# Cell scan: matmuls in tiles of 128 columns, and a half's new state added up right behind the weighing of its tanh

## The chip, the cores and the metric

One core of a Trainium2 chip runs the whole program; the other cores are idle. The metric is the device time of one execution in microseconds (us), and lower is better. The engines of the core run side by side and meet at semaphores: TensorE (PE in the profile; PEld are its weight loads), VectorE (DVE), ScalarE (ACT), GpSimd (POOL) and SyncE (SP), which issues the transfers of the scan.

## What is computed

The kernel is a chain of eight residual blocks over x of shape (16, 256, 128). The change touches the first one alone, a recurrent cell that walks 256 time steps one after the other. Each of 16 batch rows has 4 blocks (of which the 2 with the largest routing logits are updated), and each block holds a 32 x 32 state S:

```
def step(S, inp):
    logits_t, k_t, v_t, beta_t, q_t = inp
    ...
    kn = k_t / (norm(k_t) + 1e-06)
    retrieved = einsum('bnij,bnj->bni', S, kn)
    delta = v_t - retrieved
    outer = delta[..., :, None] * kn[..., None, :]
    S_upd = tanh(beta_t[..., None] * S + outer)
    w = uw[..., None, None]
    S_new = (1.0 - w) * S + w * S_upd
    Sq = einsum('bnij,bj->bni', S_new, q_t)
    ...
    return (S_new, out_t)
S_final, outs = lax.scan(step, S0, (logits, k, v, beta, q))
```

Everything is in float32. kn, v, beta, w and 1 - w of all steps are worked out ahead of the scan (`cell_prepare`), and the output from Sq behind it (`cell_output`); both stay as they are.

## The kernel before

`cell_scan` holds the state in `S`, 128 partitions by 4 slabs of 128 columns. A partition is a pair of a batch row of its slab and a j; a column is a pair of a block n and an i. Slabs 0 and 1 are half 0, slabs 2 and 3 are half 1 (`half(tile, h)`, 256 columns). The two halves don't depend on each other and are worked on in turn, so a time step has two half-steps, and the scan has 512 of them. The names below are those of the inner functions; a half-step of half h is:

- `read` (PE): `S` of the half against a small matrix `lhs1` of keys and queries gives `psR`, the retrieved values and Sq.
- `take_read` (DVE): `psR` times a 0/1 `mask` goes to `dm`, beside rows of v that transfers have put there.
- `decay_state` (DVE): `decay` = S * beta.
- `change` (PE): the identity times `decay`, and onto it `lhs2` (keys) times `dm` (retrieved values and v), both in `psP`.
- tanh (ACT): `psU` = tanh(`psP`).
- `weigh` (DVE): `wt` = `psU` * w. `keep_state` (POOL): `keep` = S * (1 - w). `update` (DVE): S = `wt` + `keep`.

The order on each engine is written out by hand in the program, and each engine goes through its own list in that order. Every eight steps SP fetches new gates, keys and values into one of two buffers (`load`) and writes Sq out of `dm` (`store`). The profile writes the matrices `lhs1` as cell1s_lhs, and `dm` and `lhs2` as cell_dm and cell_lhs. A float32 matmul is two passes in the trace, so one call has two LDWEIGHTS and two MATMUL records.

Of the kernel before, what the change touches and what calls it, by code (L numbers as in the profile page):

```python
# [12 lines left out]
P = 128  # L13
# [1908 lines left out]
def cell_stage(nc, name, X, ident, a):  # L1922
# [10 lines left out]
    with nc.cleanup_on_exit(), ExitStack() as whole:  # L1933
# [4 lines left out]
        dm = out.sb("dm", [P, 2, CH, 2, 256])  # L1938
# [222 lines left out]
def cell_scan(nc, name, ident, a, knqT, lhs2, dm, kn_dram, v_dram, gate_dram, sq_dram):  # L2161
# [4 lines left out]
    ROWS, VAL, DEEP, WIDE, Q = 40, 64, 104, 72, 5  # L2166
    with nc.cleanup_on_exit(), ExitStack() as ctx:
        st = Stage(nc, ctx, name + "s")
        gate = st.sb("gate", [P, 2, CH, 4, FR])
        lhs1 = [st.sb(f"lhs1_{r}", [P, CH * 2 * ROWS + 32]) for r in range(2)]  # L2170
# [4 lines left out]
        mask = st.sb("mask", [ROWS, 256])  # L2175
        own = st.sb("own", [P, 4])
        psR = [st.ps(f"psR{h}", [P, 512]) for h in range(2)]
        psP = [st.ps(f"psP{h}", [P, 512]) for h in range(2)]
# [10 lines left out]
        pre_ready = [st.sem(f"pre_ready{h}") for h in range(2)]  # L2189
        u_ready = [st.sem(f"u_ready{h}") for h in range(2)]  # L2190
# [7 lines left out]
        with nc.Block() as block:  # L2198

            @block.sync  # L2200
            def _(sp):
                def load(k):
# [10 lines left out]
                    for x in range(2):  # L2213
                        for b in range(4):
                            src = kn_dram[steps, x:4:2, :, b, :].rearrange("s h n j -> n s h j")
                            for side in range(2):
                                row = side * VAL + x * 20 + b * Q
                                sp.dma_start(lhs2[row:row + BL, r, :, :, b * NS:(b + 1) * NS], src)\
                                    .then_inc(rows_in[r], 16)
                        for n in range(BL):  # L2220
                            row, col = VAL + x * 20 + n, x * 128 + n * NS
# [4 lines left out]
                def store(k, n):  # L2226
# [3 lines left out]
                    for x in range(2):  # L2230
                        for h in range(2):
                            row = x * 20 + BL
                            sp.dma_start(sq_dram[2 * h + x, :, k * CH:k * CH + n],
                                         dm[row:row + 3 * Q + 1:Q, r, 0:n, h, x * 128:(x + 1) * 128])\
                                .then_inc(sq_out[r], 16)
# [47 lines left out]
            def _(dve):  # L2283
# [10 lines left out]
                def take_read(t, h):  # L2294
# [4 lines left out]
                    v.tensor_tensor(dm[0:ROWS, k % 2, s, h], psR[h][0:ROWS, 0:256], mask[:], ALU.mult)\  # L2299
# [28 lines left out]
                weigh(T - 1, 1)  # L2328
                take_read(T, 0)
                update(T - 1, 1)  # L2330
# [3 lines left out]
            def _(act):  # L2334
                for t in range(T):
                    for h in range(2):
                        act.wait_ge(pre_ready[h], t + 1)
                        nc.scalar.activation(psU[h][:, 0:256], psP[h][:, 0:256], ACT.Tanh).then_inc(u_ready[h], 1)  # L2338

            @block.tensor  # L2340
            def _(pe):
                def read(t, h):
# [3 lines left out]
                    at = s * 80 + h * ROWS  # L2346
                    nc.tensor.matmul(psR[h][0:WIDE, 0:256], lhs1[k % 2][:, at:at + WIDE],  # L2347
                                     half(S, h).rearrange("p q f -> p (q f)"), start=True, stop=True)\
# [240 lines left out]
```

## Time and profile before

| | |
|---|---|
| median of 3 runs | 3681.97 us (3681.46 to 3689.34) |
| the profiled execution's own time | 3684.76 us |
| its span, first to last instruction | 3682.6 us |
| mean granted TensorE clock, whole span | 0.799 |
| PE busy, whole span | 2585.1 us (70%) |
| DVE busy, whole span | 1986.5 us (54%) |
| POOL busy, whole span | 1113.3 us (30%) |
| ACT busy, whole span | 1080.3 us (29%) |

The span begins and ends with instructions of the program; what lies around it is 2.2 us. The shares are means over stages that are limited by different things, so they say little on the scan. There the views to read are the groups of its lines, and the rows in order of time, where one half-step after the other repeats the same pattern. In such a row the number at the front is the start, the second the duration, and square brackets hold the idle time of the engine before it and who ended it.

### The profile page before, as it was taken

What the parts mean: (1) busy time and instruction counts of PE and PEld (TensorE: products, weight loads), DVE (VectorE), ACT (ScalarE), POOL (GpSimd) and SP (SyncE); (2) the same over time, 40 slices, a digit from 0 to 9 for tenths busy, and PEclk for the clock granted to TensorE, in tenths of its full rate; (3) what the DMA queues carried; (4) which work ended last, traced back from release to release, by engine and by line L of the source; (5) the groups of instructions that cost most, each with busy time, mean ns of one, the idle gap of its engine ahead of it and who ended that gap; (6) DMA issues with size and microseconds to landing.
All of it is one profiled execution on the core that took longest, in us unless ns stands there. A gap on an engine that the chain in (4) does not pass through costs nothing. (4 is left out here: it accounts for less than half of the span.)

```text
span 3682.6 us, 52617 instructions
## 1 busy us (share of the span) xinstructions
PE 2585.1 (70%) x18246; PEld 1759.9 (48%) x18246; DVE 1986.5 (54%) x4350; ACT 1080.3 (29%) x1867; POOL 1113.3 (30%) x1833
## 2 busy tenths in 40 slices
PE   5588888888885679999966499604766577504766
PEld 2344444444443446666544377304655255204655
DVE  5577777777775356666333556392111476392111
ACT  4111111111112335555423256201111266201111
POOL 1334334333332311111012400103443554103443
PEclk9899999999996879999988689655555599755555
DMA  2434333333321000000000000102332100103332
GB/s 82 95 82 82 82 82 82 82 82 82 81 57 36 9 1 2 2 2 2 2 6 12 6 3 4 47 0 66 66 67 43 36 4 4 47 0 66 66 68 41
DMA packets 228844, 154.68 MB, mean 42 GB/s; under 512 B 119164, under 2 KB 218772, under 8 KB 224532
## 3 DMA queue, kind: packets, MB, share of 16 engines
q1 hardware_dynamic: 203286, 135.06, 16.3%
q0 software_dynamic: 16896, 12.60, 2.5%
q10 hardware_dynamic: 8448, 4.20, 0.4%
q8 instruction: 131, 2.15, 0.2%
q14 instruction: 83, 0.68, 0.1%
HBM read 127.57 MB, written 23.21 MB: 41 GB/s over the span
## 5 line engine op out<-in xcount | busy, mean ns | idle before, releaser
L2266 POOL TENSOR_TENSOR cell1s_keep<-cell1s_S,cell1s_gate 128x256 f32<-128x256 f32 x512 | 315.3, 616 | 617.7 <-DVE cell1s_decay L2291 617.7
L2359 PE MATMUL cell1s_psP<-cell_dm,cell_lhs 104*128 104x256 f32 x1024 | 358.2, 431 | 200.5 <-DVE cell_dm L2299 193.6
L2338 ACT ACTIVATE cell1s_psU<-cell1s_psP 128x256 f32<-128x256 f32 x512 | 188.4, 368 | 838.4 <-PE cell1s_psP L2359 838.4
L2359 PEld LDWEIGHTS cell1s_psP<-cell_dm,cell_lhs 104*128 104x128 f32 x1024 | 152.9, 188 | 405.5 <-DVE cell_dm L2299 371.8
L2305 DVE TENSOR_TENSOR cell1s_wt<-cell1s_psU,cell1s_gate 128x256 f32<-128x256 f32 x512 | 217.4, 425 | 215.2 <-ACT cell1s_psU L2338 215.2
L2347 PE MATMUL cell1s_psR<-cell1s_S,cell1s_lhs 128*72 128x256 f32 x1028 | 308.4, 381 | 15.7 <-POOL cell1s_lhs L2259 14.4
L2354 PE MATMUL cell1s_psP<-cell1s_decay,ident 128*128 128x256 f32 x1024 | 305.4, 380 | 8.3 <-DVE cell1s_decay L2291 8.3
L782 DVE TENSOR_REDUCE cluster_nmax<-cluster_psQ 128x2 f32<-128x512 f32 x256 | 165.0, 687 | 160.4 <-PE cluster_psQ L973 159.5
L2291 DVE TENSOR_TENSOR cell1s_decay<-cell1s_S,cell1s_gate 128x256 f32<-128x256 f32 x512 | 217.4, 425 | 32.9 <-DMA cell1s_gate<-cell_gate 13.0
L2354 PEld LDWEIGHTS cell1s_psP<-cell1s_decay,ident 128*128 128x128 f32 x1024 | 188.9, 188 | 65.9 <-DVE cell1s_decay L2291 14.6
L2299 DVE TENSOR_TENSOR cell_dm<-cell1s_psR,cell1s_mask 40x256 f32<-40x256 f32 x514 | 208.4, 405 | 1.0 <-PE cell1s_psR L2347 0.9
L2312 DVE TENSOR_TENSOR cell1s_S<-cell1s_wt,cell1s_keep 128x256 f32<-128x256 f32 x512 | 208.1, 407 | 0.0
L732 POOL TENSOR_TENSOR cluster_slots<-cluster_ce,cluster_crec 128x512 f32<-128x512 f32 x64 | 67.0, 1048 | 390.0 <-DVE cluster_crec L776 389.9
L2347 PEld LDWEIGHTS cell1s_psR<-cell1s_S,cell1s_lhs 128*72 128x72 f32 x1028 | 146.6, 143 | 69.5 <-POOL cell1s_lhs L2259 14.7
L557 DVE TENSOR_SCALAR moe6e_y<-moe6e_psY,moe_wgt 128x128 f32<-128x128 f32 x48 | 16.8, 350 | 278.3 <-PE moe6e_psY L585 278.3
L557 DVE TENSOR_SCALAR moe8e_y<-moe8e_psY,moe_wgt 128x128 f32<-128x128 f32 x48 | 16.8, 350 | 278.3 <-PE moe8e_psY L585 278.3
L1614 DVE TENSOR_REDUCE causal_nmax<-causal_psQ 128x2 f32<-128x512 f32 (+1 forms) x192 | 123.6, 685 | 72.9 <-PE causal_psQ L1767 70.5
L576 PE MATMUL moe6e_psH<-moe6e_xgT,moe6e_w 128*128 128x128 f32 x384 | 99.4, 440 | 90.5 <-ACT moe6e_xgT L539 90.5
L576 PE MATMUL moe8e_psH<-moe8e_xgT,moe8e_w 128*128 128x128 f32 x384 | 99.4, 440 | 90.4 <-ACT moe8e_xgT L539 90.4
L871 ACT ACTIVATE cluster_prob<-cluster_psK 128x1024 f32<-128x1024 f32 x128 | 131.0, 1023 | 101.3 <-PE cluster_psK L987 101.3
L987 PE MATMUL cluster_psK<-cluster_strips 41*128 41x256 f32 x1024 | 148.1, 409 | 4.2 <-ACT cluster_prob L871 2.5
L973 PE MATMUL cluster_psQ<-cluster_strips 40*128 40x256 f32 x1024 | 137.4, 387 | 3.6 <-DVE cluster_nmax L782 2.1
(477 smaller groups left out, 5541.2 us busy)
## 6 DMA issues: line engine op xcount, KB each, us to landing
cell1s_gate<-cell_gate SPq DMA_DIRECT2D x128, 544.0 KB, 8.6
moe6e_w<-in_m_w SPq DMA_DIRECT2D x48, 256.0 KB, 2.7
moe8e_w<-in_m_w SPq DMA_DIRECT2D x48, 256.0 KB, 2.7
cell_lhs<-cell_kn SPq DMA_DIRECT2D x512, 8.0 KB
cell_dm<-cell_v SPq DMA_DIRECT2D x256, 8.0 KB
moe6e_w<-in_m_w SPq DMA_DIRECT2D x48, 64.0 KB, 2.5
moe8e_w<-in_m_w SPq DMA_DIRECT2D x48, 64.0 KB, 2.5
cell_v<-cell1p_raw SPq DMA_DIRECT2D x8, 256.0 KB, 2.5
```

The source lines that it names most:

```text
L576: last = nc.tensor.matmul(psH[:, q % 2, s], w1[:, q, s], xgT[:, q], start=True, stop=True)
L782: v.tensor_reduce(nmax[:, i % 2, :, b, n], psQ[:, b].rearrange("p (t k) -> p t k", t=2), AX, ALU.max, negate=True).then_inc(max_ready, 1)
L987: last = mm(psK[:, r, t * 2 * P:(t + 1) * 2 * P], strips[rows, i % STRIPS, 1, n, t * P:(t + 1) * P], strips[rows, i % STRIPS, 0, n], start ...
L2266: g.tensor_tensor(half(keep, h).rearrange("p q (n i) -> p q n i", n=BL), half(S, h).rearrange("p q (n i) -> p q n i", n=BL), om.unsqueeze( ...
L2291: v.tensor_tensor(half(decay, h), half(S, h), gate[:, r, t % CH, 2 * h:2 * h + 2, 0:BL * NS], ALU.mult).then_inc(decay_ready[h], 1)
L2299: v.tensor_tensor(dm[0:ROWS, k % 2, s, h], psR[h][0:ROWS, 0:256], mask[:], ALU.mult)\
L2305: v.tensor_tensor(half(wt, h).rearrange("p q (n i) -> p q n i", n=BL), psU[h][:, 0:256].rearrange("p (q n i) -> p q n i", q=2, n=BL), w.un ...
L2312: v.tensor_tensor(half(S, h), half(wt, h), half(keep, h), ALU.add).then_inc(s_ready[h], 1)
L2338: nc.scalar.activation(psU[h][:, 0:256], psP[h][:, 0:256], ACT.Tanh).then_inc(u_ready[h], 1)
L2347: nc.tensor.matmul(psR[h][0:WIDE, 0:256], lhs1[k % 2][:, at:at + WIDE], half(S, h).rearrange("p q f -> p (q f)"), start=True, stop=True)\
L2354: nc.tensor.matmul(psP[h][:, 0:256], ident[:], half(decay, h).rearrange("p q f -> p (q f)"), start=True, stop=False)
L2359: nc.tensor.matmul(psP[h][:, 0:256], lhs2[0:DEEP, k % 2, s, h], dm[0:DEEP, k % 2, s, h], start=False, stop=True).then_inc(pre_ready[h], 1)
```

## The change

The names are those of `cell_scan`; its lines in the new program are one or more further down.

- Each matmul over 256 columns becomes two over 128. The two of `read` write to rows 0 to 31 and 32 to 63 of `psR`, with 32 columns of weights each. The identity's two write to two banks of `psP`.
- The product with `dm`, one matmul of 104 rows before, becomes four of 32 rows: first the two of the v rows (64 to 95 and 96 to 127), which need no `dm_ready`, and then, behind a new semaphore `v_added` that the second of them raises on PE itself, the two of the rows of `take_read` (0 to 31 and 32 to 63).
- `dm`, `mask` and `psR` are laid out so that `take_read` covers 64 x 128 in place of 40 x 256. Nothing is added to the transfers: same number, same bytes.
- tanh reads `psP` out of two banks, same size.
- DVE's order is changed: `update` of a half stands right behind its `weigh`, ahead of the other half's `take_read`, and `decay_state` of the half just updated stands behind that `take_read`.

```diff
-                    v.tensor_tensor(dm[0:ROWS, k % 2, s, h], psR[h][0:ROWS, 0:256], mask[:], ALU.mult)\
+                    v.tensor_tensor(dm[0:2 * STRIP, k % 2, s, h], psR[h][0:2 * STRIP, 0:P], mask[:], ALU.mult)\
...
+                decay_state(0, 0)
                 for t in range(T):
-                    decay_state(t, 0)
                     if t:
                         weigh(t - 1, 1)
+                        update(t - 1, 1)
                     take_read(t, 0)
-                    if t:
-                        update(t - 1, 1)
                     decay_state(t, 1)
                     weigh(t, 0)
+                    update(t, 0)
                     take_read(t, 1)
-                    update(t, 0)
+                    if t + 1 < T:
+                        decay_state(t + 1, 0)
...
-                    nc.tensor.matmul(psR[h][0:WIDE, 0:256], lhs1[k % 2][:, at:at + WIDE],
-                                     half(S, h).rearrange("p q f -> p (q f)"), start=True, stop=True)\
-                        .then_inc(r_ready[h], 1)
+                    for x in range(2):
+                        at = s * 4 * PART + (2 * h + x) * PART
+                        last = nc.tensor.matmul(psR[h][x * STRIP:(x + 1) * STRIP, 0:P],
+                                                lhs1[k % 2][:, at:at + STRIP], S[:, 2 * h + x],
+                                                start=True, stop=True)
+                    last.then_inc(r_ready[h], 1)
 
                 def change(t, h):
                     k, s = t // CH, t % CH
                     pe.wait_ge(decay_ready[h], t + 1)
-                    nc.tensor.matmul(psP[h][:, 0:256], ident[:], half(decay, h).rearrange("p q f -> p (q f)"),
-                                     start=True, stop=False)
+                    for x in range(2):
+                        nc.tensor.matmul(psP[h][:, x, 0:P], ident[:], decay[:, 2 * h + x], start=True, stop=False)
                     if s == 0 and h == 0:
                         pe.wait_ge(rows_in[k % 2], 16 * ROW_DMAS * (k // 2 + 1))
-                    pe.wait_ge(dm_ready[h], t + 1)
-                    nc.tensor.matmul(psP[h][:, 0:256], lhs2[0:DEEP, k % 2, s, h], dm[0:DEEP, k % 2, s, h],
-                                     start=False, stop=True).then_inc(pre_ready[h], 1)
+                    for side in (VAL, 0):
+                        if side == 0:
+                            pe.wait_ge(dm_ready[h], t + 1)
+                            pe.wait_ge(v_added[h], t + 1)
+                        for x in range(2):
+                            rows = slice(side + x * STRIP, side + (x + 1) * STRIP)
+                            last = nc.tensor.matmul(psP[h][:, x, 0:P], lhs2[rows, k % 2, s, h],
+                                                    dm[rows, k % 2, s, h], start=False, stop=side == 0)
+                        last.then_inc(v_added[h] if side else pre_ready[h], 1)
```

This is DVE's list before, somewhere in the middle of the scan, from one `update` on (psU0 and psR0 belong to half 0, psU1 and psR1 to half 1):

```order
L2312 TENSOR_TENSOR cell1s_S<-cell1s_wt,cell1s_keep 128x256
L2291 TENSOR_TENSOR cell1s_decay<-cell1s_S,cell1s_gate 128x256
L2305 TENSOR_TENSOR cell1s_wt<-cell1s_psU0,cell1s_gate 128x256
L2299 TENSOR_TENSOR cell1_dm<-cell1s_psR1,cell1s_mask 40x256
L2312 TENSOR_TENSOR cell1s_S<-cell1s_wt,cell1s_keep 128x256
L2291 TENSOR_TENSOR cell1s_decay<-cell1s_S,cell1s_gate 128x256
L2305 TENSOR_TENSOR cell1s_wt<-cell1s_psU1,cell1s_gate 128x256
```

The same place now:

```order
L2292 TENSOR_TENSOR cell1s_decay<-cell1s_S,cell1s_gate 128x256
L2306 TENSOR_TENSOR cell1s_wt<-cell1s_psU0,cell1s_gate 128x256
L2313 TENSOR_TENSOR cell1s_S<-cell1s_wt,cell1s_keep 128x256
L2300 TENSOR_TENSOR cell1_dm<-cell1s_psR1,cell1s_mask 64x128
L2292 TENSOR_TENSOR cell1s_decay<-cell1s_S,cell1s_gate 128x256
L2306 TENSOR_TENSOR cell1s_wt<-cell1s_psU1,cell1s_gate 128x256
```

Before, the other half's take (out of psR1) stood right behind the weighing of psU0; now the sum of half 0 stands between the two.

PE's list before, for half 1 and half 0 of a step and the next:

```order
L2347 MATMUL cell1s_psR1<-cell1s_S,cell1s_lhs1_1 72x256
L2354 MATMUL cell1s_psP1<-cell1s_decay,ident 128x256
L2359 MATMUL cell1s_psP1<-cell1_dm,cell1_lhs2 128x256
L2347 MATMUL cell1s_psR0<-cell1s_S,cell1s_lhs1_1 72x256
L2354 MATMUL cell1s_psP0<-cell1s_decay,ident 128x256
L2359 MATMUL cell1s_psP0<-cell1_dm,cell1_lhs2 128x256
```

And now:

```order
L2351 MATMUL cell1s_psR1<-cell1s_S,cell1s_lhs1_1 32x128 x2
L2360 MATMUL cell1s_psP1<-cell1s_decay,ident 128x128 x2
L2369 MATMUL cell1s_psP1<-cell1_dm,cell1_lhs2 128x128 x4
L2351 MATMUL cell1s_psR0<-cell1s_S,cell1s_lhs1_1 32x128 x2
L2360 MATMUL cell1s_psP0<-cell1s_decay,ident 128x128 x2
L2369 MATMUL cell1s_psP0<-cell1_dm,cell1_lhs2 128x128 x4
```

The order of the kinds is the same; three matmuls of a half-step have become eight, and the last two of the four onto `psP` are those that wait for the take.

## Rows read from the trace of the kernel before

**Rows 1.** The page: span, and two groups of the scan (busy, mean ns | idle before).

```profile
span 3682.6 us, 52617 instructions
...
L2359 PE MATMUL cell1s_psP<-cell_dm,cell_lhs 104*128 104x256 f32 x1024 | 358.2, 431 | 200.5 <-DVE cell_dm L2299 193.6
...
L2305 DVE TENSOR_TENSOR cell1s_wt<-cell1s_psU,cell1s_gate 128x256 f32<-128x256 f32 x512 | 217.4, 425 | 215.2 <-ACT cell1s_psU L2338 215.2
```

**Rows 2.** One line's instructions, `weigh`: ns min/median/max, first and last start.

```profile
L2305 DVE TENSOR_TENSOR cell1s_wt<-cell1s_psU,cell1s_gate x512: 423/425/426, 125.9 to 1119.9; 128x256 f32<-128x256 f32 x171
```

**Rows 3.** Timeline of one half-step in the scan (start us, us).

```profile
704.04 0.42 DVE L2305 TENSOR_TENSOR cell1s_wt<-cell1s_psU,cell1s_gate 128x256 f32<-128x256 f32 x1 [0.40 <-ACT cell1s_psU L2338]
...
704.38 0.41 DVE L2299 TENSOR_TENSOR cell_dm<-cell1s_psR,cell1s_mask 40x256 f32<-40x256 f32 x1
704.72 0.41 DVE L2312 TENSOR_TENSOR cell1s_S<-cell1s_wt,cell1s_keep 128x256 f32<-128x256 f32 x1
704.84 0.30 PEld L2359 LDWEIGHTS cell1s_psP<-cell_dm,cell_lhs 104*128 104x128 f32 x2 [0.78 <-DVE cell_dm L2299]
704.84 0.70 PE L2359 MATMUL cell1s_psP<-cell_dm,cell_lhs 104*128 104x256 f32 x2 [0.37 <-DVE cell_dm L2299]
705.15 0.42 DVE L2291 TENSOR_TENSOR cell1s_decay<-cell1s_S,cell1s_gate 128x256 f32<-128x256 f32 x1
...
705.58 0.37 ACT L2338 ACTIVATE cell1s_psU<-cell1s_psP 128x256 f32<-128x256 f32 x1 [1.57 <-PE cell1s_psP L2359]
...
705.66 0.61 POOL L2266 TENSOR_TENSOR cell1s_keep<-cell1s_S,cell1s_gate 128x256 f32<-128x256 f32 x1 [1.00 <-DVE cell1s_decay L2291]
...
705.98 0.42 DVE L2305 TENSOR_TENSOR cell1s_wt<-cell1s_psU,cell1s_gate 128x256 f32<-128x256 f32 x1 [0.40 <-ACT cell1s_psU L2338]
```

**Rows 4.** Groups by form, DVE, another stage (2100 to 2340 us).

```profile
L1185 DVE TENSOR_TENSOR rows_slots<-rows_psA,rows_bqkv 128x256 f32<-128x256 f32 x31 | 12.9, 416 | 8.1 <-PE rows_psA L1305 8.1
L1206 DVE TENSOR_TENSOR rows_o<-rows_psF,rows_inv 128x128 f32<-128x128 f32 x32 | 9.3, 291 | 1.1
L1188 DVE TENSOR_TENSOR rows_values<-rows_psA,rows_bqkv 128x128 f32<-128x128 f32 x31 | 8.7, 279 | 0.0
```

**Rows 5.** Timeline of the same stage: matmuls of 16 and 17 rows in 32-row strips.

```profile
2249.96 0.19 PEld L1345 LDWEIGHTS rows_psQ<-rows_strips 16*128 16x128 f32 x2 [0.36 <-DVE rows_nmax L1197]
2249.96 0.38 PE L1345 MATMUL rows_psQ<-rows_strips 16*128 16x128 f32 x2
...
2249.98 0.38 PE L1355 MATMUL rows_psK<-rows_strips 17*128 17x128 f32 x2
...
2250.18 0.28 PE L1345 MATMUL rows_psQ<-rows_strips 16*128 16x128 f32 x2
```

**Rows 6.** Timeline of PE a little later: three changes of the matmuls' shape.

```profile
2250.86 0.28 PE L1355 MATMUL rows_psK<-rows_strips 17*128 17x128 f32 x2
2251.07 0.66 PE L1313 MATMUL rows_psL<-ident,rows_slots 128*128 128x128 f32 x4
2251.56 0.38 PE L1383 MATMUL rows_psF<-ident,rows_o 128*128 128x128 f32 x2
2251.87 1.08 PE L1366 MATMUL rows_psO<-rows_prob,rows_values 128*32 128x128 f32 x32
2252.88 0.38 PE L1345 MATMUL rows_psQ<-rows_strips 16*128 16x128 f32 x2
```

**Rows 7.** Stretches: PE busy first, PEclk third from the end; then two groups of matmuls.

```profile
400.00:1000.00 600.00, 482.59 (x1854) 293.01 (x1854) 464.16 (x1236) 113.71 (x309) 238.92 (x464) 1.00 0.39 81
...
3040.00:3080.00 40.00, 32.25 (x704) 21.87 (x700) 28.96 (x65) 26.68 (x34) 23.06 (x54) 0.96 0.01 4
2520.00:2680.00 160.00, 112.86 (x437) 95.81 (x437) 22.63 (x47) 28.28 (x55) 72.15 (x113) 0.50 0.34 69
...
L576 PE MATMUL moe6e_psH<-moe6e_xgT,moe6e_w 128*128 128x128 f32 x384 | 99.4, 440 | 90.5 <-ACT moe6e_xgT L539 90.5
...
L281 PE MATMUL ffn_psZ<-ffn_w,ffn_yT 128*128 128x128 f32 x512 | 61.4, 278 | 12.5 <-ACT ffn_yT L259 12.5
```

More of the change, by code:

```diff
@@ L1937, in cell_stage @@
         lhs2 = out.sb("lhs2", [P, 2, CH, 2, P])
-        dm = out.sb("dm", [P, 2, CH, 2, 256])
+        dm = out.sb("dm", [P, 2, CH, 2, P])
         cell_prepare(nc, name, X, ident, a, sm, knqT, lhs2, dm, kn_dram, v_dram, gate_dram)
@@ L2169, in cell_scan @@
         gate = st.sb("gate", [P, 2, CH, 4, FR])
-        lhs1 = [st.sb(f"lhs1_{r}", [P, CH * 2 * ROWS + 32]) for r in range(2)]
+        lhs1 = [st.sb(f"lhs1_{r}", [P, CH * 4 * PART + 12]) for r in range(2)]
         S = st.sb("S", [P, 4, BL * NS])
@@ L2174, in cell_scan @@
         wt = st.sb("wt", [P, 4, BL * NS])
-        mask = st.sb("mask", [ROWS, 256])
+        mask = st.sb("mask", [2 * STRIP, P])
         own = st.sb("own", [P, 4])
         psR = [st.ps(f"psR{h}", [P, 512]) for h in range(2)]
-        psP = [st.ps(f"psP{h}", [P, 512]) for h in range(2)]
+        psP = [st.ps(f"psP{h}", [P, 2, 512]) for h in range(2)]
         psU = [st.ps(f"psU{h}", [P, 512]) for h in range(2)]
@@ L2189, in cell_scan @@
         pre_ready = [st.sem(f"pre_ready{h}") for h in range(2)]
+        v_added = [st.sem(f"v_added{h}") for h in range(2)]
         u_ready = [st.sem(f"u_ready{h}") for h in range(2)]
@@ L2216, in load @@
                             for side in range(2):
-                                row = side * VAL + x * 20 + b * Q
+                                row = side * VAL + x * STRIP + b * Q
                                 sp.dma_start(lhs2[row:row + BL, r, :, :, b * NS:(b + 1) * NS], src)\
@@ L2220, in load @@
                         for n in range(BL):
-                            row, col = VAL + x * 20 + n, x * 128 + n * NS
+                            row, col = VAL + x * STRIP + n, n * NS
                             sp.dma_start(dm[row:row + 3 * Q + 1:Q, r, :, :, col:col + NS],
@@ L2231, in store @@
                         for h in range(2):
-                            row = x * 20 + BL
+                            row = x * STRIP + BL
                             sp.dma_start(sq_dram[2 * h + x, :, k * CH:k * CH + n],
-                                         dm[row:row + 3 * Q + 1:Q, r, 0:n, h, x * 128:(x + 1) * 128])\
+                                         dm[row:row + 3 * Q + 1:Q, r, 0:n, h])\
                                 .then_inc(sq_out[r], 16)
@@ L2316, in _ @@
                 dve.wait_ge(loaded, 32)
+                decay_state(0, 0)
                 for t in range(T):
-                    decay_state(t, 0)
                     if t:
                         weigh(t - 1, 1)
+                        update(t - 1, 1)
                     take_read(t, 0)
-                    if t:
-                        update(t - 1, 1)
                     decay_state(t, 1)
                     weigh(t, 0)
+                    update(t, 0)
                     take_read(t, 1)
-                    update(t, 0)
+                    if t + 1 < T:
+                        decay_state(t + 1, 0)
                 weigh(T - 1, 1)
+                update(T - 1, 1)
                 take_read(T, 0)
-                update(T - 1, 1)
                 take_read(T, 1)
@@ L2483, in lay_cell @@
     a["a_lower"] = rows(np.tril(np.ones((4, 4), np.float32), -1))
-    mask = np.zeros((2, 4, 5, 2, 4, 32), np.float32)
-    for x in range(2):
-        for n in range(4):
-            mask[x, :, n, x, n] = 1
-        mask[x, :, 4, x] = 1
-    a["a_mask"] = mask.reshape(40, 256)
+    mask = np.zeros((2, 32, 128), np.float32)
+    mask[:, :20] = np.tile(np.concatenate([np.kron(np.eye(4), np.ones((1, 32))), np.ones((1, 128))]), (4, 1))
+    a["a_mask"] = mask.reshape(64, 128)
     a["a_own"] = np.repeat(np.eye(4, dtype=np.float32), 32, axis=0)
```

6 lines of the change are left out of this document (3 added, 3 removed).

## The prediction

> **What bounds the kernel now.** I read the page first. It gives the span and, by lines, what each engine waits for; in the scan the vector engine's only idle time of size is 215 us ahead of `weigh`, for the tanh, and PE idles 200 us ahead of the product with `dm`, for the take [rows 1]. The two engines wait for each other, so the scan is a latency chain and no engine is full. The line of `weigh` then gives the length: 512 of them from 125.9 to 1119.9 us, 994.0 / 511 = 1.945 us a half-step [rows 2]. The scan is 27% of the span, and the change touches nothing else; every 0.01 us of a half-step is worth 5.1 us.
>
> The timeline shows which chain it is [rows 3]. Count from W = 704.04, where a `weigh` begins. The other half's `take_read` begins at W + 0.34: the vector engine starts an independent instruction some 0.08 us before the one ahead of it ends. The take lasts 0.405 and ends at W + 0.75. PE starts the product with `dm` at W + 0.80, and its last pass ends 0.70 later, at W + 1.50. The tanh starts 0.04 later, lasts 0.37, and `weigh` of that half begins at W + 1.94, where the pattern repeats. So a half-step is
>
> 0.34 (weigh to take) + 0.41 (take) + 0.05 + 0.70 (product) + 0.04 + 0.37 (tanh) + 0.03 = 1.94 us.
>
> Everything else hides in it. `update` and `decay_state` fill the time in which the vector engine would wait for the tanh anyway, and still leave 0.40 us idle. The read and the identity product run on PE behind the product with `dm`; `keep_state` on POOL (0.61) starts when `decay_state` ends and is needed more than one half-step later. All durations are from the one profiled execution.
>
> **The new order on the vector engine.** `update` now stands between `weigh` and the other half's take, that is, on the chain. It reads what `weigh` has just written, so it can't begin early: it waits for `weigh` to end and for its semaphore. The only row of such a handoff on this engine is `update` to `decay_state`, which also reads the result just written: 704.72 to 705.15 with a duration of 0.41, so 0.02 behind its end; the step from the take's end to PE is 0.04 to 0.05, the widest such gap in these rows [rows 3]. `weigh` is 0.425 long and I take 0.04 for the handoff, so `update` begins at W + 0.465. From `update` to the take is an independent step, priced like take to `update` before, 0.34 less rounding: 0.33. The take thus begins at W + 0.795, not at W + 0.34: **+0.46 us**. Moving `decay_state` behind the take costs nothing: it ends at about W + 1.41, PE needs it only behind the read of that half (W + 1.9, below), and POOL's `keep_state` then runs to W + 2.05, with the `update` that wants it at W + 2.5. Had the update not depended on `weigh`, this term would be 0.33; that is its lower bound.
>
> **The narrower take.** 64 x 128 in place of 40 x 256. No row has this form. In another stage the same kind of instruction out of PSUM takes 416 ns for 256 columns and 279 to 291 for 128 [rows 4], a difference of 125 to 137 ns. I take **-0.13 us** (405 to 275 ns). That the number of partitions rises I take as free, since the 40-row take (405) costs hardly less than 128 rows (416).
>
> **The product with `dm` in strips.** What is left behind the take is two matmuls of 32 rows and 128 columns on different strips of rows, two passes each. The nearest rows are those of a stage that works in 32-row strips [rows 5]. There LDWEIGHTS and matmuls start together at 2249.96 behind a wait; the first passes end 0.38 later, and the second passes run from 2250.18 for 0.28, that is, end 0.50 after the start. Four strips do this at once (L1355 starts 0.02 behind L1345 and keeps step), so two strips don't queue for each other either. Before it was 0.70; now 0.50: **-0.20 us**. The bounds: were the strips to run one after the other, two more passes of 0.11 would follow, 0.72, no gain. Were the weights loaded ahead of the wait, the exposed 0.11 would go, 0.39. In the trace the LDWEIGHTS of this product starts with the take's end and not ahead of it, with 0.78 idle before it [rows 3], so I take 0.50.
>
> **Sum of the chain.** +0.46 - 0.13 - 0.20 = +0.13 us; 1.94 becomes 2.07. The tanh over two banks has the same elements and is taken at 0.37.
>
> **Does PE keep up?** Its list of a half-step is longer: product with `dm`, read, identity, v rows, then the wait for its own `v_added`. Going round, with the start of the product at 0: its second passes start at 0.22 [rows 5]. From the start of the last pass of one shape to the first weights of the next shape the trace has 0.21 (2250.86 to 2251.07) [rows 6]; a pass streams 0.11 of that, so a change of shape leaves a gap of some 0.10. The read begins at 0.43. Its form, 128 rows and 32 columns of weights, stands in L1366: 32 passes, four abreast, in 1.08, so 0.05 + 8 x 0.107 + 0.17; with two rounds the last pass starts at 0.16, and the identity 0.21 later, at 0.80. Four passes of the identity's form take 0.66, of which the last starts at 0.38 [rows 6]; the v rows begin at 1.39 and end 0.50 later, at 1.89. With 0.05 for the semaphore the next product could start at **1.94**. That is 0.13 less than the chain needs, so PE isn't the bound, but its cover is thin: the terms rest on three gaps and a handoff to itself that no row shows. The Trainium skill (TensorEngine Tiling, Key Properties) says that a change of tiling mode drains TensorE; this speaks against a kernel that goes through three modes in each half-step. The rows above show the cost to be 0.10 and not a whole drain, and a gap of the whole 0.17 that follows the last streamed column in place of 0.10 would make PE's round 1.94 + 3 x 0.07 = 2.15, 41 us more than my sum; this is where the third case below begins.
>
> **Total.** 512 x 0.13 = 66.6, say 66 us. 3684.8 (the profiled execution's own time) + 66 = 3750.8. That execution was 2.8 us above the median of the runs, so against the median it is 3748.
>
> **Other cases.** A measurement of this kernel tells apart about 0.2%, 7.4 us.
>
> 1. *The chain as summed*, PE behind it: 2.05 to 2.09 a half-step, +57 to +77 us. Chance 0.56.
> 2. *Strips in series*: the two row strips don't overlap. Then the chain is 2.07 + 0.22 = 2.29, and PE's round, with the v rows and the product 0.22 longer each and the read some 0.2, is 2.6: (2.6 - 1.94) x 512 = +338 us, 4020. Against it: the strips in rows 5 keep step. Chance 0.05.
> 3. *PE is the bound*: the strips overlap, but the changes of shape or the wait for `v_added` cost more than in rows 6. With 0.07 to 0.11 more at each of three changes the round is 2.15 to 2.27: +107 to +169 us, 3789 to 3851. For it: the matmuls that I price have no waits between them. Chance 0.17.
> 4. *Weights ahead of the wait*: the product is 0.39, the chain 2.07 - 0.11 = 1.96, +10 us, 3692; with the take at 0.26 it is no change. For it speaks only that PE loads weights early elsewhere: LDWEIGHTS of the read in the scan overlap the product ahead of them. The Trainium skill (TensorE: Matmul & The Clock Gate, Step-by-step: what each phase is for) says that PE pulls LDWEIGHTS ahead of matmuls in flight; whether past a semaphore it doesn't need, rows 3 answer with no. Chance 0.09, half of it within 0.2%.
> 5. *Faster*: the product's tail must be shorter than 0.70 - 0.46 + 0.13 = 0.37 for the new kernel to win at all. The mechanism would be that both weights lie ready and only one pass is left to see: 0.28, as one pass of this form has [rows 5]. The chain is then 1.85: -46 us, 3636. Against it: the hi and lo passes of one strip start 0.11 or more apart in all rows. Chance 0.06.
> 6. *The clock falls.* The scan runs at a granted clock of 1.00, the upper of the two levels (2.4 GHz), with PE busy 80%; a stage with strips, gaps of a microsecond and PE busy 81% has 0.96, and one at 71% has 0.50 [rows 7]. After the change PE's records cover more of the time, its streamed columns fewer. At 0.50 a matmul of 128 x 128 has 440 ns against 278 at full clock; with that factor of 1.58 PE's round is 3.07, +579 us. Chance 0.07.
>
> **How the numbers follow.** The likeliest is case 1, 3748. Cases 2, 5 and 6 together are 0.18 and stay outside; the range takes in 4 and 3, from 3688 to 3845. Faster by over 0.2%: case 5, 0.06. Within 0.2%: half of case 4 and a little for a handoff cheaper than priced, 0.06. Slower by over 0.2%: the rest, 0.88.
>
> **What the profile after would show.** `weigh` starts 2.07 us apart, 512 of them in some 1058 us. On the vector engine the take starts 0.79 to 0.80 behind `weigh`, lasts 0.27 to 0.28, and the idle time ahead of `weigh` grows from 0.40 to about 0.65, still ended by the tanh. PE's first weights of the last pair start 0.05 behind the take, and its last pass ends 0.50 behind that. All other stages keep their times. I am wrong if PE's product starts later than the take's end plus 0.05 (case 3: the wait is then ended by PE's own v rows), if the pair takes 0.39 or 0.72, or if the update starts less than 0.4 behind `weigh`.

## The result, and the profile after

The changed kernel is slower by a fifth: 4439.65 us (median of 4 runs, 4434.98 to 4441.57) against 3681.87, a ratio of 1.205 with a 95% interval of 1.203 to 1.207. The forecast was 3748, range 3688 to 3845. Of the cases named, it is the sixth, the clock, which had a chance of 0.07.

The page after shows it in two lines of its second part. Each digit of PEclk is the granted TensorE clock in a fortieth of the span:

```profile
span 4432.8 us, 63345 instructions
...
PE   4899999999999999866999966597147748740776
...
PEclk8555555555555555577999988698555558955555
```

Slices 2 to 17, all of the scan, stand at 0.5. In the kernel before, the scan had 1.00 [rows 7]. PE is busy for nine tenths of the time and more, and yet has the lower of its two levels, 1.2 GHz. The stretches (PE busy first, PEclk third from the end) say so in numbers, from the first half-steps on:

```profile
126.00:130.00 4.00, 3.84 (x22) 2.58 (x20) 1.73 (x6) 0.37 (x1) 1.09 (x3) 0.50 1.04 218
...
126.00:1860.00 1734.00, 1653.16 (x8146) 1094.13 (x8144) 699.71 (x2038) 187.31 (x509) 391.29 (x757) 0.50 0.22 45
```

Both kernels enter the scan at 0.50, after a stretch in which PE mostly waited. In the kernel before the clock was back up after a few microseconds of scan; in the changed one it never rises. The same stretch of the kernel before, and the next:

```profile
126.00:130.00 4.00, 4.00 (x11) 2.52 (x11) 2.96 (x8) 0.37 (x1) 0.93 (x2) 0.50 1.01 209
130.00:134.00 4.00, 3.25 (x13) 1.97 (x12) 2.70 (x8) 0.74 (x2) 1.54 (x3) 0.96 1.03 209
```

The line of `weigh`, as in [rows 2], and two groups of the page, as in [rows 1]:

```profile
L2306 DVE TENSOR_TENSOR cell1s_wt<-cell1s_psU,cell1s_gate x512: 424/425/426, 124.9 to 1865.7; 128x256 f32<-128x256 f32 x171
```

```profile
L2369 PE MATMUL cell1s_psP<-cell_dm,cell_lhs 32*128 32x128 f32 x4096 | 815.6, 493 | 88.2 <-PE cell1s_psP L2369 81.3
...
L2306 DVE TENSOR_TENSOR cell1s_wt<-cell1s_psU,cell1s_gate 128x256 f32<-128x256 f32 x512 | 217.7, 425 | 1031.0 <-ACT cell1s_psU L2340 1031.0
...
L2300 DVE TENSOR_TENSOR cell_dm<-cell1s_psR,cell1s_mask 64x128 f32<-64x128 f32 x514 | 141.3, 275 | 0.7 <-PE cell1s_psR L2351 0.7
```

A half-step is (1865.7 - 124.9) / 511 = 3.407 us, where it was 1.945. From the first `weigh` to the last the scan takes 1740.8 us where it took 994.0, and that is 747 of the 750 us between the two profiled executions. The idle time of the vector engine ahead of `weigh` went from 215 to 1031 us. The timeline of one half-step, to be held against [rows 3]:

```profile
703.57 0.64 PE L2351 MATMUL cell1s_psR<-cell1s_S,cell1s_lhs 128*32 128x128 f32 x4
703.67 0.37 ACT L2340 ACTIVATE cell1s_psU<-cell1s_psP 128x256 f32<-128x256 f32 x1 [3.04 <-PE cell1s_psP L2369]
704.08 0.43 DVE L2306 TENSOR_TENSOR cell1s_wt<-cell1s_psU,cell1s_gate 128x256 f32<-128x256 f32 x1 [2.00 <-ACT cell1s_psU L2340]
...
704.14 1.22 PE L2360 MATMUL cell1s_psP<-cell1s_decay,ident 128*128 128x128 f32 x4
704.54 0.42 DVE L2313 TENSOR_TENSOR cell1s_S<-cell1s_wt,cell1s_keep 128x256 f32<-128x256 f32 x1
704.88 0.28 DVE L2300 TENSOR_TENSOR cell_dm<-cell1s_psR,cell1s_mask 64x128 f32<-64x128 f32 x1
705.08 0.41 DVE L2292 TENSOR_TENSOR cell1s_decay<-cell1s_S,cell1s_gate 128x256 f32<-128x256 f32 x1
...
705.29 0.80 PE L2369 MATMUL cell1s_psP<-cell_dm,cell_lhs 32*128 32x128 f32 x4
...
706.22 0.53 PEld L2369 LDWEIGHTS cell1s_psP<-cell_dm,cell_lhs 32*128 32x128 f32 x4 [0.42 <-issue]
706.25 0.79 PE L2369 MATMUL cell1s_psP<-cell_dm,cell_lhs 32*128 32x128 f32 x4 [0.16 <-PE cell1s_psP L2369]
```

The vector engine does just what was forecast: the update starts 0.46 behind `weigh`, the take 0.34 behind that and lasts 0.275. But the take ends at 705.16, and the product that waits for it starts at 706.22: when the take ends, PE is still at the identity, the v rows are yet to come, and the wait is ended by PE itself. PE goes round with 0.16 us of idle time, the handoff to itself: read 0.57 (703.57 to 704.14), identity 1.15, v rows 0.96 with the handoff, product 0.72, 3.40 in all, from start to start. So PE is the bound, at half clock.

### The profile page after: what moved, and what is told of

Its sections match the earlier page's. It is cut to its first block and busy times, and to the rows that moved or that the text cites. A ratio compares the mean times of both kernels' runs of the same rounds, so it can differ in the third digit from the quotient of the medians.

```text
span 4432.8 us, 63345 instructions
## 1 busy us (share of the span) xinstructions
PE 3447.5 (78%) x23370; PEld 2373.7 (54%) x23370; DVE 1921.2 (43%) x4350; ACT 1080.9 (24%) x1867; POOL 1109.7 (25%) x1833
## 5 line engine op out<-in xcount | busy, mean ns | idle before, releaser
L2369 PE MATMUL cell1s_psP<-cell_dm,cell_lhs 32*128 32x128 f32 x4096 | 815.6, 493 | 88.2 <-PE cell1s_psP L2369 81.3
L2369 PEld LDWEIGHTS cell1s_psP<-cell_dm,cell_lhs 32*128 32x128 f32 x4096 | 528.9, 306 | 339.1 <-issue 331.9
L2360 PE MATMUL cell1s_psP<-cell1s_decay,ident 128*128 128x128 f32 x2048 | 626.4, 462 | 8.5 <-DVE cell1s_decay L2292 8.5
L2360 PEld LDWEIGHTS cell1s_psP<-cell1s_decay,ident 128*128 128x128 f32 x2048 | 475.6, 323 | 205.2 <-issue 196.2
L2351 PE MATMUL cell1s_psR<-cell1s_S,cell1s_lhs 128*32 128x128 f32 x2056 | 329.9, 421 | 14.5 <-POOL cell1s_lhs L2260 13.6
L2313 DVE TENSOR_TENSOR cell1s_S<-cell1s_wt,cell1s_keep 128x256 f32<-128x256 f32 x512 | 217.5, 425 | 17.6
L2351 PEld LDWEIGHTS cell1s_psR<-cell1s_S,cell1s_lhs 128*32 128x32 f32 x2056 | 96.5, 140 | 130.1 <-issue 116.3
L2300 DVE TENSOR_TENSOR cell_dm<-cell1s_psR,cell1s_mask 64x128 f32<-64x128 f32 x514 | 141.3, 275 | 0.7 <-PE cell1s_psR L2351 0.7
L576 PEld LDWEIGHTS moe8e_psH<-moe8e_xgT,moe8e_w 128*128 128x128 f32 x384 | 85.5, 328 | 104.2 <-ACT moe8e_xgT L539 65.3
L576 PEld LDWEIGHTS moe6e_psH<-moe6e_xgT,moe6e_w 128*128 128x128 f32 x384 | 85.5, 328 | 104.0 <-ACT moe6e_xgT L539 65.4
```

The lines of the kernel that those rows point to most:

```text
L576: last = nc.tensor.matmul(psH[:, q % 2, s], w1[:, q, s], xgT[:, q], start=True, stop=True)
L2300: v.tensor_tensor(dm[0:2 * STRIP, k % 2, s, h], psR[h][0:2 * STRIP, 0:P], mask[:], ALU.mult)\
L2313: v.tensor_tensor(half(S, h), half(wt, h), half(keep, h), ALU.add).then_inc(s_ready[h], 1)
L2351: last = nc.tensor.matmul(psR[h][x * STRIP:(x + 1) * STRIP, 0:P], lhs1[k % 2][:, at:at + STRIP], S[:, 2 * h + x], start=True, stop=True)
L2360: nc.tensor.matmul(psP[h][:, x, 0:P], ident[:], decay[:, 2 * h + x], start=True, stop=False)
L2369: last = nc.tensor.matmul(psP[h][:, x, 0:P], lhs2[rows, k % 2, s, h], dm[rows, k % 2, s, h], start=False, stop=side == 0)
```

## Experiments

The kernel before was run beside each set; its median there was 3686 to 3692 us. "Half-step" is worked out from the first and last start of `weigh`, the clock is that of a stretch in the middle of the scan.

| kernel | row tiles | half-step, us | clock | time, us |
|---|---|---|---|---|
| before | no | 1.945 | 1.00 | 3682 |
| changed | yes | 3.407 | 0.50 | 4440 |
| e1_order_alone | no | 2.504 | 0.91 | 3971 |
| e2_tiles_alone | yes | 3.413 | 0.50 | 4431 |
| e3_identity_twice | yes | 4.267 | 0.50 | 4874 |
| e4_warm_start | yes | 3.388 | 0.50 | 4440 |
| e5_read_tiles | no | 2.286 | 1.00 | 3864 |
| e6_row_strips | yes | 3.593 | 0.50 | 4528 |
| e7_no_tiling | no | 2.287 | 1.00 | 3857 |
| e8_no_tiling_old_order | no | 1.823 | 1.00 | 3621 |
| e9_four_strips | yes | 3.461 | 0.50 | 4459 |
| e10_no_v_rows | yes | 2.454 | 0.50 | 3947 |
| e11_64_row_tiles | yes | 4.213 | 0.50 | 4848 |
| e12_identity_six | yes | 4.291 | 1.00 | 4892 |
| e13_added_strips | yes, as extra work | 3.607 | 0.50 | 4538 |
| e14_read_tiles_old_order | no | 1.824 | 1.00 | 3626 |

### Which part brings the clock down: order or tiles

**e1_order_alone.** The kernel before, with the changed list of the vector engine:

```diff
...
                     if t:
                         weigh(t - 1, 1)
+                        update(t - 1, 1)
                     take_read(t, 0)
-                    if t:
-                        update(t - 1, 1)
...
```

> The kernel before with the new order of the vector engine alone: matmuls over 256 columns as before, update right behind weigh. The main theory says that the changed kernel lost its time because TensorE's granted clock never rose from 0.50 in the scan, which follows from its tiles, and that the order costs only what was summed for it: 0.46 us a half-step with the clock at 1.00, so 2.40 us a half-step and 3682 + 235 = about 3917 us. The rival, that the order is what keeps the clock down (PE waits longer between its matmuls), expects a granted clock of 0.50 here too and some 2.9 to 3.0 us a half-step, 4180 to 4230 us.

3970.92 us (3964.48 to 3980.0), ratio 1.078 (1.075 to 1.081). The timeline, and a stretch:

```profile
700.43 0.42 DVE L2305 TENSOR_TENSOR cell1s_wt<-cell1s_psU,cell1s_gate 128x256 f32<-128x256 f32 x1 [0.86 <-ACT cell1s_psU L2339]
700.89 0.42 DVE L2312 TENSOR_TENSOR cell1s_S<-cell1s_wt,cell1s_keep 128x256 f32<-128x256 f32 x1
701.23 0.41 DVE L2299 TENSOR_TENSOR cell_dm<-cell1s_psR,cell1s_mask 40x256 f32<-40x256 f32 x1
...
701.70 0.70 PE L2360 MATMUL cell1s_psP<-cell_dm,cell_lhs 104*128 104x256 f32 x2 [0.84 <-DVE cell_dm L2299]
...
702.83 0.42 DVE L2305 TENSOR_TENSOR cell1s_wt<-cell1s_psU,cell1s_gate 128x256 f32<-128x256 f32 x1 [0.86 <-ACT cell1s_psU L2339]
```

```profile
400.00:800.00 400.00, 282.77 (x958) 172.04 (x958) 240.85 (x640) 58.51 (x159) 123.50 (x240) 0.91 0.31 63
```

At full clock a half-step is 2.40 (700.43 to 702.83), to the hundredth what was summed: the order alone costs 0.46. The other 0.10 of the mean of 2.504 are 54 us that no term held: the clock is 0.91 on average, since it falls for a while and comes back (0.50 from 414 to 416 us, 1.00 from 418 on), and while it is down PE's own work takes longer. The order doesn't hold the clock down, but with it PE idles 0.84 us ahead of each product, and the clock isn't steady any more.

**e2_tiles_alone.** The changed kernel with the vector engine's list of before (the whole change of that list, reversed).

> The changed kernel with the vector engine's old order: tiles of 128 columns alone. Main theory: at a granted clock of 0.50 PE's own round is the bound at 3.41 us a half-step, the vector engine idles 2.00 us in each, so its order doesn't matter: 4440 us within 0.5%, clock 0.50. Rival (the order is to blame): the clock rises to 1.00 and the time is near or below 3682 us, since the chain is then 1.94 - 0.13 - 0.20 = 1.61 us and PE's round 1.94 us.

4431.01 us (4428.36 to 4432.52), 0.2% under the changed kernel, clock 0.50. The tiles alone make the whole loss, and with PE as the bound the order costs next to nothing.

**e4_warm_start.** Full-array matmuls once, ahead of the scan's first product:

```diff
+                        if t == 0:
+                            for n in range(48):
+                                nc.tensor.matmul(psR[1][:, 256:384], ident[:], decay[:, 0], start=True, stop=True)
```

> The changed kernel with 48 float32 matmuls of the identity, 128 columns each, once, right ahead of the scan's first product (into a free part of a PSUM bank; 96 passes, 10 to 20 us). They should raise the granted clock to 1.00 before the scan proper. If the changed kernel only fails to raise the clock but would keep it, the scan then runs as was predicted, 2.07 us a half-step, about 3765 us. If it can't keep it either, the clock falls back to 0.50 after some microseconds and the time is 4440 us plus the burst, 4445 to 4465 us.

4440.2 us, just under the 4445 to 4465 that were expected for a clock that falls again. This is the run in which the forecast can be seen and its end too. The stretches are the burst, the scan's start, the fall, and later:

```profile
130.00:138.00 8.00, 8.00 (x73) 8.00 (x71) 0.00 (x0) 0.00 (x0) 0.00 (x0) 0.98 0.63 118
138.00:154.00 16.00, 14.63 (x127) 9.69 (x125) 9.62 (x28) 2.73 (x8) 4.98 (x10) 1.00 0.05 8
154.00:158.00 4.00, 3.84 (x23) 2.67 (x20) 2.03 (x6) 0.58 (x2) 1.21 (x3) 0.53 0.00 0
200.00:400.00 200.00, 190.62 (x941) 126.13 (x940) 80.49 (x235) 21.71 (x59) 45.44 (x89) 0.50 0.19 39
```

While the clock is at 1.00, a half-step looks like this (the first row is the product of the half-step before, which is released by PE itself):

```profile
138.84 0.49 PE L2372 MATMUL cell1s_psP<-cell_dm,cell_lhs 32*128 32x128 f32 x4 [0.16 <-PE cell1s_psP L2372]
...
140.90 0.49 PE L2372 MATMUL cell1s_psP<-cell_dm,cell_lhs 32*128 32x128 f32 x4 [0.16 <-DVE cell_dm L2300]
...
141.32 0.41 PE L2351 MATMUL cell1s_psR<-cell1s_S,cell1s_lhs 128*32 128x128 f32 x4
...
141.66 0.71 PE L2360 MATMUL cell1s_psP<-cell1s_decay,ident 128*128 128x128 f32 x4
...
141.84 0.42 DVE L2306 TENSOR_TENSOR cell1s_wt<-cell1s_psU,cell1s_gate 128x256 f32<-128x256 f32 x1 [0.66 <-ACT cell1s_psU L2340]
...
142.30 0.49 PE L2372 MATMUL cell1s_psP<-cell_dm,cell_lhs 32*128 32x128 f32 x4
142.64 0.27 DVE L2300 TENSOR_TENSOR cell_dm<-cell1s_psR,cell1s_mask 64x128 f32<-64x128 f32 x1
...
142.97 0.38 PE L2372 MATMUL cell1s_psP<-cell_dm,cell_lhs 32*128 32x128 f32 x2 [0.17 <-DVE cell_dm L2300]
```

Product to product is 142.97 - 140.90 = 2.07 us, the forecast half-step. The product in strips takes 0.49 (0.50 forecast), the take starts 0.80 behind `weigh`, the idle time ahead of `weigh` is 0.66 (0.65), and the wait for the product is ended by the take. The chain was right; it lives for some 16 us, and then the clock falls and stays down.

### Which tiles, and whether it is their presence

**e3_identity_twice.** More full-array work:

```diff
-                    for x in range(2):
-                        nc.tensor.matmul(psP[h][:, x, 0:P], ident[:], decay[:, 2 * h + x], start=True, stop=False)
+                    for again in range(2):
+                        for x in range(2):
+                            nc.tensor.matmul(psP[h][:, x, 0:P], ident[:], decay[:, 2 * h + x], start=True,
+                                             stop=again == 0)
```

> The changed kernel with more work on TensorE: the identity's pair of matmuls is issued twice in each half-step, the second pair overwriting the first, so the result is the same. If the clock stays down because PE streams too little through the array in a half-step, the added full-array matmuls raise it to 1.00, and more work is faster: PE's round 1.94 + 0.43 = 2.37 us a half-step, 3684 + 512 x 0.43 = about 3905 us. If the strips themselves or the changes of shape keep the clock down, it stays at 0.50 and the round grows by the pair, 0.85 us: 4.26 us a half-step, about 4875 us.

4873.96 us, clock 0.50: a second pair isn't enough. The pair costs 4.267 - 3.407 = 0.86 us, which also confirms that PE's round is the bound.

**e5_read_tiles**, **e6_row_strips**, **e7_no_tiling** and **e8_no_tiling_old_order** take the tiles apart. The product without row tiles (e5, e7, e8); `lhs2` has a copy for each slab, with zeros in the other slab's rows:

```diff
-                    for side in (VAL, 0):
...
+                    pe.wait_ge(dm_ready[h], t + 1)
+                    for x in range(2):
+                        last = nc.tensor.matmul(psP[h][:, x, 0:P], lhs2[:, k % 2, x, s, h],
+                                                dm[:, k % 2, s, h], start=False, stop=True)
+                    last.then_inc(pre_ready[h], 1)
```

The read without column tiles (e6, e7, e8); `lhs1` is laid out with zeros between the slabs' weights:

```diff
-                        at = s * 4 * PART + (2 * h + x) * PART
-                        last = nc.tensor.matmul(psR[h][x * STRIP:(x + 1) * STRIP, 0:P],
-                                                lhs1[k % 2][:, at:at + STRIP], S[:, 2 * h + x],
-                                                start=True, stop=True)
+                        at = s * 384 + h * 192 + x * 64
+                        last = nc.tensor.matmul(psR[h][0:72, 0:P], lhs1[k % 2][:, at:at + 72],
+                                                S[:, 2 * h + x], start=x == 0, stop=x == 1)
```

> The changed kernel with only the read in column tiles (two tiles of 128 rows and 32 columns). The product with dm is done without row strips: for each slab one matmul over all 128 rows of dm, with a copy of lhs2 that has zeros in the other slab's rows, so the v rows need no pass of their own and no v_added. Theory 1, the row strips (4 of 8 matmuls, and the extra pass over the v rows) keep the granted clock down: here it is 1.00 and a half-step 1.94 + 0.46 - 0.13 = 2.27 us, since the product takes 0.70 again; about 3855 us. Theory 2, the column tiles of the read do: clock 0.50, PE's round at half clock about 0.57 + 1.15 + 1.1 = 2.8 us or the chain at half clock, 2.27 + 0.6, so 2.85 us, about 4150 us.

> The changed kernel with only the product with dm in row strips, v rows first, as changed. The read is done without column tiles: two matmuls of 128 rows and 72 columns that add up in psR, with zeros in lhs1 where the other slab's rows are. Theory 1 (row strips): the clock stays at 0.50 and PE's round is a little longer than the changed kernel's 3.41 us, 0.4 more for the read, so 3.7 to 3.8 us a half-step, about 4600 us. Theory 2 (column tiles): the clock is 1.00 and the half-step 2.07 to 2.1 us, about 3755 us. Were it neither alone but the sum of all, both this and the run with read tiles would have the clock at 1.00.

> Neither row strips nor column tiles, but still matmuls of 128 columns, the take of 64 x 128 and the new order: the read as in the run with row strips alone, the product as in the run with read tiles alone. Both theories expect the clock at 1.00 and 1.94 + 0.46 - 0.13 = 2.27 us a half-step, 3855 us. A third theory, that short matmuls of 128 columns by themselves keep the clock down (more weights loaded per streamed column), expects 0.50 here too and some 2.9 us a half-step.

> As the run without tiling, with the vector engine's old order. If the order costs 0.46 us a half-step and the narrow take gives 0.13, and nothing else of the change is worth having, this is 1.94 - 0.13 = 1.81 us a half-step with the clock at 1.00: 3682 - 512 x 0.13 = about 3615 us, faster than the kernel before by 1.8%. The rival, that the narrow take is not on the chain or is eaten up by twice as many weight loads on PE (8 passes each, exposed 0.1 us more in the read), expects 3670 to 3690 us.

e5 3863.61 us, e6 4527.96, e7 3857.16, e8 3621.43. The row strips are the cause and the column tiles are not; matmuls of 128 columns by themselves aren't either. (e6 has 3.593 us a half-step where 3.7 to 3.8 was expected: against the changed kernel its read costs 0.19 more and not 0.4.) The stretches of e5 and e6:

```profile
400.00:1000.00 600.00, 444.92 (x3153) 311.46 (x3152) 360.83 (x1050) 96.78 (x263) 202.97 (x394) 1.00 0.33 67
```

```profile
400.00:1000.00 600.00, 573.48 (x2675) 454.18 (x2674) 229.68 (x668) 61.46 (x167) 129.30 (x252) 0.50 0.23 46
```

Here the busy share misleads: PE is busy 74% at the upper level and 96% at the lower. e5 and e7 have 2.29, the summed 2.27 and 0.02. e8 is the part of the change that was worth having, the narrow take (with matmuls of 128 columns over the whole array):

```profile
700.89 0.42 DVE L2307 TENSOR_TENSOR cell1s_wt<-cell1s_psU,cell1s_gate 128x256 f32<-128x256 f32 x1 [0.41 <-ACT cell1s_psU L2340]
...
701.23 0.27 DVE L2301 TENSOR_TENSOR cell_dm<-cell1s_psR,cell1s_mask 64x128 f32<-64x128 f32 x1
701.43 0.41 DVE L2314 TENSOR_TENSOR cell1s_S<-cell1s_wt,cell1s_keep 128x256 f32<-128x256 f32 x1
...
701.56 0.71 PE L2364 MATMUL cell1s_psP<-cell_dm,cell_lhs 128*128 128x128 f32 x4 [0.22 <-DVE cell_dm L2301]
```

It is faster than both kernels: ratio to the kernel before 0.982 (0.9805 to 0.9836), a small gain but clear of noise, and 1.823 us a half-step where 1.81 was summed.

**e9_four_strips**, **e10_no_v_rows**, **e11_64_row_tiles.** e9 sets two matmuls `ident[rows]` times `ident[rows]` on the two free strips beside each pair. e10 leaves out the v rows (v is not added):

```diff
-                    for side in (VAL, 0):
-                        if side == 0:
-                            pe.wait_ge(dm_ready[h], t + 1)
-                            pe.wait_ge(v_added[h], t + 1)
+                    for side in (0,):
+                        pe.wait_ge(dm_ready[h], t + 1)
```

e11 uses tiles of 64 rows:

```diff
-                            rows = slice(side + x * STRIP, side + (x + 1) * STRIP)
-                            last = nc.tensor.matmul(psP[h][:, x, 0:P], lhs2[rows, k % 2, s, h],
+                            rows = slice(side, side + VAL)
+                            last = nc.tensor.matmul(psP[h][:, x, 0:P], lhs2[rows, k % 2, x, s, h],
```

> The changed kernel with two more strip matmuls issued ahead of each pair of them, on the two row strips that the pair leaves free (identity rows times identity rows, into columns of PSUM that nothing reads; the result is the same). Four strips then run abreast in both products, as in the other stage's rows that were the basis of the strips' price. Theory 1a, the pairs leave half of the array's rows without work and that holds the clock down: the clock rises to 1.00 and a half-step is 2.07 to 2.1 us, 3750 to 3770 us. Theory 1b, strips hold it down however many run abreast (or the handoffs between the passes do): 0.50, PE's round 3.41 us or a little more, 4440 to 4500 us.

> The changed kernel with the pair of strip matmuls of the v rows and its wait for v_added left out: v is not added, so the state is another one, the instructions of all other parts are the same. If PE's round at half clock is the bound as read from the trace, it loses the 0.93 us of that pair: 2.48 us a half-step with the clock at 0.50, unless the chain at half clock (2.07 and about 0.35 for the product) is close behind it: 2.48, about 3965 us. If half as many strip matmuls let the clock rise, it is 2.07 us, 3750 us.

> The changed kernel with row tiles of 64 rows in place of strips of 32: v rows 64 to 127 first, then rows 0 to 63, each pair of matmuls one behind the other on the same rows (a copy of lhs2 with zeros in the other slab's rows). The product behind the take then takes 0.70 in place of 0.50. If row tiles of any height keep the clock at 0.50, PE's round is 3.41 + 2 x 0.43 = 4.2 to 4.3 us, about 4860 us. If only the 32-row strips do (the one at a time counts as little as it fills), the clock is 1.00 and PE's round 1.94 + 2 x 0.21 = 2.37 us, the chain 2.27: 2.37, about 3905 us.

e9 4459.2 us, e10 3946.74, e11 4847.83, all at 0.50. Four strips abreast take hardly longer than two (3.461 against 3.407), but the clock doesn't follow. Without the v rows and their handoff the round is 2.454 (2.48 forecast) and the clock still down, so it isn't the handoff. Nor is it idle time between matmuls, since PE's records leave none here:

```profile
400.00:1000.00 600.00, 600.00 (x2934) 396.62 (x2935) 336.25 (x980) 89.79 (x244) 188.79 (x367) 0.50 0.33 67
```

Taller tiles (e11) don't help.

**e12_identity_six** issues the identity's pair six times (`range(6)` and `stop=again < 5` in the diff of e3). **e13_added_strips** is e5 and:

```diff
+                    for x in range(2):
+                        rows = slice(VAL + x * STRIP, VAL + (x + 1) * STRIP)
+                        spare = psU[h] if x else psR[1 - h]
+                        nc.tensor.matmul(spare[:, 256:384], ident[rows], ident[rows], start=True, stop=True)
                     pe.wait_ge(dm_ready[h], t + 1)
```

**e14_read_tiles_old_order** is e5 with the vector engine's old list.

> The changed kernel with the identity's pair issued six times in each half-step, each pair overwriting the one before, so the result is the same. If row tiles hold the clock down by their presence, it stays at 0.50 and PE's round is 3.41 + 5 x 0.85 = 7.66 us, about 6620 us. If full-array work can outweigh them, the clock is 1.00 and the round 1.94 + 5 x 0.43 = 4.07 us, about 4775 us.

> The kernel of the run with only the read in tiles (clock 1.00, 2.28 us a half-step), with one pair of 32-row strip matmuls added ahead of the wait for the take, of identity rows, into columns of PSUM that nothing reads. PE is idle 0.58 us there and the pair with its changes of shape takes about 0.53, so on the chain it costs nothing. If row tiles hold the clock down by their presence, it falls to 0.50 and the half-step becomes PE's round at half clock, some 3.4 to 3.6 us, 4430 to 4540 us. If what counts is how much TensorE does, more work can't lower the clock: 1.00 and 3860 to 3880 us.

> The run without tiling in the old order (3621 us), with the read in two column tiles instead. The chain is the same 1.81 us and PE has less to do, so the time is the same within 0.3% if the chain is all that counts, 3615 to 3630 us. If the shorter round of PE lets the clock fall at times, it is slower.

e12 4891.66 us, e13 4538.5, e14 3625.57 (ratio 0.982, 0.979 to 0.986). The stretches from 400 to 1000 us of e12 and of e13:

```profile
400.00:1000.00 600.00, 577.73 (x5041) 493.47 (x5041) 192.43 (x560) 51.55 (x140) 108.33 (x211) 1.00 0.19 38
```

```profile
400.00:1000.00 600.00, 600.00 (x2664) 424.28 (x2664) 228.23 (x664) 61.31 (x167) 128.25 (x250) 0.50 0.22 46
```

e13 and e5 are the sharpest pair of the set: e13 is e5 with nothing but two added strip matmuls a half-step (and the changes of shape to them and back), in time in which PE was idle, as this row of e5 shows:

```profile
701.05 0.71 PE L2365 MATMUL cell1s_psP<-cell_dm,cell_lhs 128*128 128x128 f32 x4 [0.58 <-DVE cell_dm L2300]
```

They take its clock from 1.00 to 0.50 and cost 675 us. "How much TensorE does" can't explain that. Changes of shape as such don't either: the read in column tiles of e14 has two in each half-step of 1.82 us, at 1.00, and e6, with the strips' two in 3.59 us, is at 0.50. What no run tells apart is the strip matmuls from the changes into and out of row tiles, and none adds a full-array pair in the strips' place in e5. e12 shows the other side: the strips don't forbid the upper level, six pairs of full-array matmuls beside them bring it back. Each of the 20 added passes takes (4.29 - 2.03) / 20 = 0.113 us, with the 2.03 of the section below; at 4.29 us a half-step it is dearer than the 4.07 expected, and of no use. e14 shows column tiles to be neither harm nor gain.

## Why the prediction was wrong

- *The chain now, and the order's price.* Right: 0.46 us, seen at full clock in e1 (2.40) and in e4 (0.80 from `weigh` to the take).
- *The narrower take.* Right: 275 ns against 275; e8 has its 0.12 a half-step, with matmuls of 128 columns and nothing else of the change.
- *The product in strips.* Right at full clock: 0.49 against 0.50 (e4). Two strips, and four, do run abreast (e9).
- *PE's round.* Forecast 1.94 at full clock. Read from e4: product to read 0.42, read to identity 0.34, identity to v rows 0.64, v rows 0.49, and a handoff to itself that the rows put at 0.13 (to the weights) to 0.16 (to the matmul) at either clock, and not at 0.05; some 2.03 in all. The gap of 0.10 at a change of shape was right; the identity's four passes take 0.71 and not the 0.66 of [rows 6]. The cover was thinner than said, 0.02 to 0.05 and not 0.13, and still enough at full clock.
- *The clock.* This is the step that failed. The sum took the granted clock of 1.00 as a property of the stage, and case 6 weighed its fall by PE's busy share and by another stage's strips at 0.96 [rows 7], with a chance of 0.07. The changed kernel is busy 95% of the scan and is at 0.50. Three things were passed over. The scan begins at 0.50 in both kernels, so the question was not only whether the level would be kept but whether it would be reached; e4 shows that it is not kept either. The stages with strips [rows 5, 7] carry eight and more passes of them in a row, and those of the stage at 0.96 are in bf16, as the row below shows; neither was evidence for pairs of float32 strips among full-array matmuls. And the strips' own effect could not be read from any row of before. The text noted that the streamed columns would be fewer, and gave it little weight.
- *The price of a low clock.* 3.07 us a half-step was worked out from the ratio of two matmuls' durations, 1.58, and from a round of 1.94. It was 3.41: that is 1.68 times the 2.03 of full clock. Part of a record's duration scales less than the spacing of passes does: an added pass costs 0.113 at full clock (e12) and 0.86 / 4 = 0.215 at half (e3), a ratio of 1.9. By an estimate from the 2.07 of e4's few half-steps, a scan wholly at 1.00 would lose the 66 us of the sum; the clock adds the other 690.
- *The range.* Case 3 as worked out goes to 3851, and the range that was to take it in stops at 3845. The outcome lies far outside both.

A row of the stage at 0.96 in the kernel before:

```profile
3052.28 0.28 PE L1757 MATMUL causal_psQ<-causal_strips 24*128 24x256 bf16 x2 [1.00 <-DVE causal_nmax L1614]
```

The Trainium skill (TensorE: Matmul & The Clock Gate, What's actually happening) says that the lower rate is the default and that activity releases it. The trace agrees on the default: both kernels come out of a wait at 0.50. PE's activity in the changed scan, 96% busy by its records in the first stretch above, didn't release it; with full-array matmuls added to the same list it was released (e12).

What stays open: why row tiles bring the clock down here. Their height (e11), their number abreast (e9), and the handoff (e10) were each varied and none brings the clock back; yet the other stage [rows 5] holds 1.00 in the kernel before with strips of 16 and 17 rows, four abreast and eight passes in a row:

```profile
2200.00:2300.00 100.00, 97.86 (x1959) 78.77 (x1951) 60.36 (x133) 70.28 (x104) 0.00 (x0) 1.00 0.02 4
```

No run tells what differs there: how densely the strips come, how rare the changes into row tiles are, or what else PE does between them.

## What to carry to other kernels

Before pricing a change on TensorE, ask of the clock as of any other resource: at which level does the stage begin, what lifts it there now, and is that work still in the list afterwards? If matmuls over the whole array become row tiles, price the stage at both levels, since the lower one can turn a thin cover into the bound. And change one thing at a time: of this change the narrow take (with matmuls of 128 columns that are not row tiles) was worth 1.8%, and the order and the row strips hid it.

## What the runs showed of the hardware

- Two row-strip matmuls a half-step, added as pure extra work in idle time, took the granted clock from 1.00 to 0.50 (e5 to e13, 3864 to 4538 us). Column tiles of 32 did not (e5, e14).
- Where the burst of e4 had raised the clock to 1.00, it fell back with the strips' scan running, with PE busy 91% (14.63 of 16 us).
- Four row strips abreast cost 0.05 us a half-step more than two at half clock (e9). A change of the matmuls' shape costs some 0.10 us at full clock, worked out from 0.21 between the start of the last pass and the next shape's weights [rows 6] less 0.11 for the pass.
- A wait of PE for a semaphore that its own matmul raises costs 0.13 to 0.16 us from that matmul's end as the trace gives it, at half clock (the changed kernel) and at full clock (e4).
